# A routed expert layer on one core: slots found in two steps, scales through TensorE, tile 0 gathered like the others

**Profiler page.** How to read it: one execution, slowest core, us unless ns; L and a number is a source line. 1 busy time by engine, 2 the same in 40 slices (tenths; PEclk the granted TensorE clock), 3 DMA queues, 4 the chain that set the end, 5 groups by cost and what they waited for, 6 DMA issues and landing times.

```text
span 54.5 us, 1509 instructions
## 1 busy us (share of the span) xinstructions
PE 46.8 (86%) x470; PEld 45.0 (82%) x470; DVE 33.6 (62%) x187; ACT 24.4 (45%) x87; POOL 28.0 (51%) x52
## 2 busy tenths in 40 slices
PE   1999999999999996996979999999999998994000
PEld 1999997899999994995959999999999996983000
DVE  0009996447489699899982625976696596472000
ACT  4602556679366397076934043552354154510000
POOL 4700796000005900393377777777777777573730
PEclk9999999999999999999999999999999999999999
DMA  0398259999999999436802367732011112111110
GB/s 0 110 305 177 33 117 403 311 309 355 395 316 297 319 286 316 86 25 132 231 28 52 78 228 264 255 75 52 25 52 34 41 48 60 48 51 44 43 46 18
DMA packets 11099, 8.26 MB, mean 152 GB/s; under 512 B 2468, under 2 KB 9263, under 8 KB 11085
## 3 DMA queue, kind: packets, MB, share of 16 engines
q1 hardware_dynamic: 9880, 6.66, 43.2%
q0 software_dynamic: 608, 1.16, 8.0%
q10 hardware_dynamic: 597, 0.28, 1.8%
HBM read 6.22 MB, written 1.22 MB: 136 GB/s over the span
## 4 chain that ended last, share of the span: by engine, by line
PE 68%; DVE 14%; issue 7%; POOL 5%; DVEq 1%; POOLq 0%
PE bank L1001 17%; PE bank L1027 14%; PE bank L859 8%; PE bank L895 4%; PE bank L936 4%; PE bank L1012 4%; PE bank L985 4%; DVE top_at L649 2%; POOL out L361 2%; POOL rstd L322 2%; PE bank L992 2%; PE bank L942 2%; PE bank L928 2%; PE bank L889 2%; PE bank L873 1%
## 5 line engine op out<-in xcount | busy, mean ns | idle before, releaser
L859 PE MATMUL bank<-ones_bf 128*128 128x128 bf16 x166 | 12.3, 242 | 1.2 <-POOL ones_bf L302 1.2
L859 PEld LDWEIGHTS bank<-ones_bf 128*128 128x128 bf16 x166 | 11.6, 110 | 1.3 <-POOL ones_bf L302 1.2
L361 POOL DMA_INDIRECT out<-y_sb,dst_row x10 | 9.9, 986 | 4.3 <-DVE y_sb L806 2.1
L1027 PE MATMUL bank<-w_sb,hT 128*128 128x128 f32 (+1 forms) x80 | 10.9, 277 | 0.3 <-issue 0.2
L356 POOL DMA_INDIRECT gat<-token_rows,src_row x9 | 8.9, 987 | 4.2 <-issue 2.1
L1027 PEld LDWEIGHTS bank<-w_sb,hT 128*128 128x128 f32 x80 | 9.8, 192 | 0.7 <-issue 0.7
L322 POOL TENSOR_TENSOR rstd<-varp,half 128x4 f32<-128x4 f32 x4 | 4.2, 1044 | 11.2 <-DVE varp L615 7.9
L789 DVE TENSOR_SCALAR hT<-bank,b1T 128x128 f32<-128x128 f32 x20 | 6.1, 346 | 4.3 <-PE bank L1001 4.3
L483 ACT ACTIVATE hT<-bank,b1T 128x128 f32<-128x128 f32 x20 | 6.3, 368 | 3.0 <-PE bank L1001 2.2
L1001 PE MATMUL bank<-xsT,w_sb 128*128 128x128 f32 x56 | 7.3, 276 | 0.0
L1001 PEld LDWEIGHTS bank<-xsT,w_sb 128*128 128x128 f32 x56 | 6.7, 192 | 0.0
(11 more groups left out here) (151 smaller groups left out, 79.2 us busy)
## 6 DMA issues: line engine op xcount, KB each, us to landing
w_sb<-in_L_ffn_w SPq DMA_DIRECT2D x9, 256.0 KB, 6.1
w_sb<-in_L_ffn_w SPq DMA_DIRECT2D x1, 1024.0 KB, 8.6
w_sb<-in_L_ffn_w SPq DMA_DIRECT2D x1, 768.0 KB, 5.0
w_more<-w_sb SPq DMA_DIRECT2D x3, 256.0 KB, 3.1
token_rows<-rows SPq DMA_DIRECT2D x2, 272.0 KB, 6.0
x_sb<-in_x SPq DMA_DIRECT2D x2, 256.0 KB, 3.5
b_wide<-in_L_ffn_b SPq DMA_DIRECT2D x1, 512.0 KB, 8.8
out<-y_sb,dst_row POOLq DMA_INDIRECT x10, 2.5
```

The costliest lines, as they stand in the source:

```text
L361: pool.indirect_dma_start(out_dram, bass.IndirectOffsetOnAxis(dst_row[:, j:j + 1], 0), y_sb[:, j, :], None, bounds_check=N - 1, oob_is_err ...
L859: pe.matmul(to[:, 0:P], ones_bf[:, :], ones_bf[:, :], start=True, stop=True)
L1027: ins = pe.matmul(y_bank[j % 2][:, 0:D], hT[:, j % 2, c], w2_of(j, e, c), start=j > 0 and c == 0, stop=c == C - 1)
```

**Starting point.**

| what | value |
|---|---|
| times of three runs | 58.62, 58.28, 56.64 us (median 58.28) |
| profiled execution: its own time, its span | 56.27 us, 54.5 us |
| PE busy | 46.8 us (86%) |
| DVE busy | 33.6 us (62%) |
| POOL busy | 28.0 us (51%) |
| ACT busy | 24.4 us (45%) |
| granted TensorE clock | full in all 40 slices |
| chain that ended last, by engine | PE 68%, DVE 14%, issue 7%, POOL 5% |

**Task.**

```python
x = x + _L0_xattn_ref(_layernorm(x), ctx, Wq, bq, Wk, bk, Wv, bv)
# then, with x normalized again as xf, and added to x:
scores = softmax(xf @ gate_w + gate_b)
topk_s, topk_i = top_k(scores, 2)
wf = dispatch of topk_s to the columns topk_i           # tokens x 8 experts
for i in range(8):
    wi = wf[:, i:i + 1]
    h = relu(xf * wi @ w1[i] + b1[i])
    y = h @ w2[i] + b2[i]
    out = where(wi > 0, y, out)
```

**Modification.** The slots of own tiles are found first: a token whose rank is below 128 is in the own tile of its expert, so those one-hots (`own_token`) need no tile counts. The late tiles' slots follow in a matmul between the layers of tile 0. A token's scale is split into three bf16 parts and brought to its slot by a matmul, so the stored rows hold mean and variance in the extra columns, which `bn_aggr` writes there, and two stores from ScalarE's queue replace three from SP's. Tile 0 is gathered. Tokens are numbered as in the output, so that the slot gives the output row too. One-hots: VectorE seven and GpSimd one, instead of three, two on ScalarE and three on GpSimd.

```diff
-        WARM_START, WARM_CTX, WARM_WQ, WARM_ROUTER, WARM_RANK = 28, 9, 5, 80, 44
+        WARM_START, WARM_CTX, WARM_WQ, WARM_ROUTER, WARM_RANK, WARM_SLOT = 28, 9, 5, 80, 28, 60
...
-            sp.wait_ge(means_ready, B)
-            sp.wait_ge(rows_ready, 1)
-            sp.dma_start(rows_store[:, :, EXT:], rows[:, :, :, EXT:]...).then_inc(rows_stored, 16)
+            sp.wait_ge(rows_stored, 16 * B)
...
+            pool.tensor_tensor(chosen_token[:, :, :], chosen[:, 0:T, 1:], token[:, :]..., ALU.mult).then_inc(chosen_token_ready, 1)
...
+            pool.tensor_tensor(scale[:, :], weighted[:, :], inv_esum[:, :], ALU.mult).then_inc(scale_ready, 1)
+            step(pool.tensor_copy(scale_part[:, :, 0], scale[:, :]))
...
+            step(pool.tensor_tensor(scale_part[:, :, 1], scale[:, :], scale_part[:, :, 0], ALU.subtract))
...
-            for j in GATHERED_FIRST:
+            for j in range(S):
+                gather(j)
+            pool.wait_ge(late_src_ready, 1)
+            for j in range(S, RING):
                 gather(j)
...
+            for b in range(B):
+                act.wait_ge(x1_ready, 2 * (b + 1))
+                act.wait_ge(var_ready, B + b + 1)
+                act.dma_start(rows_store[b], rows[:, b].rearrange("p i c -> p (i c)")).then_inc(rows_stored, 16)
...
+            dve.scalar_tensor_tensor(out=own_token[:, :, :], in0=over_e(rtok[:, :], S), scalar=float(P), in1=chosen_token[:, :, :],
+                                     op0=ALU.is_lt, op1=ALU.mult).then_inc(own_token_ready, 1)
+            dve.wait_ge(lo_ready, 1)
+            for t in range(T - POOL_HOT):
+                ins = dve.tensor_scalar(lo_hot[:, t, :], lo_iota[:, :], lo[:, t:t + 1], None, ALU.is_equal)
+            ins.then_inc(dve_hot_ready, 1)
...
+            dve.wait_ge(own_ps, 1)
+            dve.tensor_scalar(src_row[:, 0:S], own_slot, -1.0, 0.0, ALU.add, ALU.max).then_inc(src_ready, 1)
+            dve.wait_ge(parts_ready, 1)
+            dve.wait_ge(own_ready, 1)
+            dve.tensor_tensor(own_scale[:, :, :, :], own..., scale_part..., ALU.mult).then_inc(own_scale_ready, 1)
...
+            late_hits()
+            scale_rows(0)
+            add_b2(0)
...
-            pe.wait_ge(hot_ready, 1)
+            pe.wait_ge(own_token_ready, 1)
+            pe.wait_ge(dve_hot_ready, 1)
             pe.wait_ge(pool_hot_ready, 1)
-            pe.wait_ge(act_hot_ready, ACT_HOT)
             for t in range(T):
-                ins = pe.matmul(bank[3][:, 0:2 * J], lo_hot[:, t, :], hit[:, t]..., start=t == 0, stop=t == T - 1)
-            ins.then_inc(slot_ps, 1)
-            pe.wait_ge(centred_ready, T)
-            for k, t in enumerate(FIRST_ORDER):
...
-                ins = pe.matmul(xsT_bank[0][:, 0:P], centred[:, t, :], first_hot[:, t, :], start=k == 0, stop=k == T - 1)
-            ins.then_inc(xsT_ps, 1)
+                ins = pe.matmul(own_slot, lo_hot[:, t, :], own_token[:, t], start=t == 0, stop=t == T - 1)
+            ins.then_inc(own_ps, 1)
+            pe.wait_ge(own_scale_ready, 1)
+            for t in range(T):
+                ins = pe.matmul(own_slot_scale..., lo_hot[:, t, :], own_scale[:, t]..., start=t == 0, stop=t == T - 1)
+            ins.then_inc(own_scale_ps, 1)
+            keep_warm(WARM_SLOT, bank[0])
...
                 if j == 0:
-                    bring_home(HOME_ORDER[:HOME_EARLY])
+                    turn_x(0)
                     layer1(0)
-                    bring_home(HOME_ORDER[HOME_EARLY:])
+                    late_slots()
                     layer2(0)
+                    late_scales()
                 elif j == 1:
                     turn_x(2)
                     layer1(1)
```

More of the change, by code:

```diff
@@ L87, in xattn_moe_kernel @@
         e_iota = sb("e_iota", [P, E])
-        j_iota = sb("j_iota", [P, J])
+        j_iota = sb("j_iota", [P, T])
         j_less_e = sb("j_less_e", [1, T, E])
@@ L108, in xattn_moe_kernel @@
         rows = sb("rows", [P, B, I, ROW])
-        stats2, mv2, varp2, rstd2 = (sb("stats2", [P, T, 6]), sb("mv2", [P, T, 2]), sb("varp2", [P, T]),
-                                     sb("rstd2", [P, T]))
+        stats2, varp2, rstd2 = sb("stats2", [P, T, 6]), sb("varp2", [P, T]), sb("rstd2", [P, T])
         zr = sb("zr", [P, T, E])
@@ L126, in xattn_moe_kernel @@
         moved = sb("moved", [P, T])
-        lo_f, away = sb("lo_f", [P, T]), sb("away", [P, T, P], F16)
-        hit = sb("hit", [P, T, 2, J], F16)
+        chosen_token, own_token = sb("chosen_token", [P, T, S], F16), sb("own_token", [P, T, S], F16)
+        own, own_scale = sb("own", [P, T, S]), sb("own_scale", [P, T, 3, S], BF16)
+        hit, hit_token = sb("hit", [P, T, T]), sb("hit_token", [P, T, T], F16)
+        hit_scale = sb("hit_scale", [P, T, 3, T], BF16)
+        scale, scale_part, scale_rest = sb("scale", [P, T]), sb("scale_part", [P, T, 3], BF16), sb("scale_rest", [P, T])
+        slot_scale = sb("slot_scale", [P, J])
         lo_hot = sb("lo_hot", [P, T, P], F16)
         src_row, dst_row = sb("src_row", [P, J], U32), sb("dst_row", [P, J], U32)
-        emptyv = sb("emptyv", [P, J])
-        row_int, part_p, part_b, part_i, part_pb = (sb(n, [P, J], I32) for n in ("row_int", "part_p", "part_b", "part_i", "part_pb"))
-        part_ie = sb("part_ie", [P, J])
+        empty = sb("empty", [P, J])
         b2_wide = sb("b2_wide", [P, E, D])
[L136 to L139, removed]
         gat = sb("gat", [P, J, ROW])
@@ L169, in xattn_moe_kernel @@
         pick_ready, weight_ready, esum_ready = sem("pick_ready"), sem("weight_ready"), sem("esum_ready")
[L170 to L174, removed]
+        lo_ready, dve_hot_ready, pool_hot_ready = sem("lo_ready"), sem("dve_hot_ready"), sem("pool_hot_ready")
+        chosen_ready, rank_ps, chosen_token_ready, scale_ready, parts_ready = (sem(n) for n in (
+            "chosen_ready", "rank_ps", "chosen_token_ready", "scale_ready", "parts_ready"))
+        rows_stored = sem("rows_stored")
+        own_token_ready, own_ps, own_scale_ready, own_scale_ps = (sem(n) for n in (
+            "own_token_ready", "own_ps", "own_scale_ready", "own_scale_ps"))
+        hit_token_ready, late_ps, hit_scale_ready, late_scale_ps = (sem(n) for n in (
+            "hit_token_ready", "late_ps", "hit_scale_ready", "late_scale_ps"))
         src_ready, dst_ready, table_ready = sem("src_ready"), sem("dst_ready"), sem("table_ready")
-        neg_mean_ready, centred_ready, own_scale_ready = sem("neg_mean_ready"), sem("centred_ready"), sem("own_scale_ready")
-        act_first_ready, dve_first_ready = sem("act_first_ready"), sem("dve_first_ready")
-        own_mask_ready, act_home_ready, dve_home_ready = sem("own_mask_ready"), sem("act_home_ready"), sem("dve_home_ready")
+        late_src_ready = sem("late_src_ready")
+        own_ready = sem("own_ready")
         gathered = [sem(f"gathered{k}") for k in range(RING)]
@@ L190, in xattn_moe_kernel @@
         x_dram = x.rearrange("b (p i) d -> b p i d", i=I)
-        rows_store = rows_dram.rearrange("(p t) c -> p t c", t=T)
+        rows_store = rows_dram.rearrange("(b p i) c -> b p (i c)", b=B, i=I)
         out_dram = out.rearrange("b s d -> (b s) d")
@@ L227, in xattn_moe_kernel @@
         HALF = C // 2
-        POOL_HOT, ACT_HOT = 3, 2
-        GATHERED_FIRST = list(range(1, RING))
+        POOL_HOT = 1
         def landed(j):
-            return 16 * (j // RING + (1 if j % RING else 0))
-        ACT_FIRST, DVE_FIRST, FIRST_ORDER = (3, 4, 1, 2), (0, 5, 6, 7), (3, 0, 4, 1, 5, 2, 6, 7)
-        ACT_HOME, DVE_HOME, HOME_ORDER, HOME_EARLY = (0, 1, 2, 3), (4, 5, 6, 7), (0, 1, 4, 2, 5, 3, 6, 7), 3
-        WARM_START, WARM_CTX, WARM_WQ, WARM_ROUTER, WARM_RANK = 28, 9, 5, 80, 44
+            return 16 * (j // RING + 1)
+        own_slot, own_slot_scale = bank[3][:, 0:S], bank[6][:, 0:3 * S].rearrange("p (k j) -> p k j", k=3)
+        late_slot, late_slot_scale = bank[1][:, 0:T], bank[1][:, T:4 * T].rearrange("p (k j) -> p k j", k=3)
+        WARM_START, WARM_CTX, WARM_WQ, WARM_ROUTER, WARM_RANK, WARM_SLOT = 28, 9, 5, 80, 28, 60
         block = ctx.enter_context(nc.Block())
@@ L259, in _ @@
                          .to_broadcast([P, E * D])).then_inc(b2_loaded, 16)
-            for b in range(B):
-                sp.wait_ge(x1_ready, 2 * (b + 1))
-                sp.dma_start(rows_store[:, b * I:(b + 1) * I, 0:EXT], rows[:, b, :, 0:EXT]).then_inc(rows_stored, 16)
-            sp.wait_ge(means_ready, B)
-            sp.wait_ge(rows_ready, 1)
-            sp.dma_start(rows_store[:, :, EXT:], rows[:, :, :, EXT:].rearrange("p b i c -> p (b i) c")).then_inc(rows_stored, 16)
+            sp.wait_ge(rows_stored, 16 * B)
             sp.dma_start(w1_sb[:, 0], w1[0]).then_inc(expert0_loaded, 16)
@@ L331, in _ @@
             pool.memset(chosen[:, T, :], 0.0)
[L332 to L336, removed]
+            for tensor, pattern, base, step_p in ((lo_iota, [[1, P]], 0, 0), (e_iota, [[1, E]], 0, 0), (j_iota, [[1, T]], S, 0),
```

(178 more changed lines are left out.)

41 lines of the change are left out of this document (6 added, 35 removed).

**Outcome.** The edit cost 1.9% of the run time.

The changed kernel takes 57.96 us (median of 6 runs, 57.72 to 59.86), the kernel before 57.85 us (median of 6, 56.54 to 58.62). The ratio is 1.019, 95% interval 1.012 to 1.026: slower by 1.2 to 2.6 per cent, so whether by more or less than 2 per cent stays open.

The account below looks back on a forecast made before the run. The prediction took TensorE, full from 32.0 us, to bound the kernel, so the start of tile 1's layer 1 moves the end. Its terms gave -0.4 to +0.7 us; weighed against the earlier times' spread: no change, 58.3 us, range 56.6 to 59.7.

Parts of the forecast that it names:

- What bounds the kernel: From the 32.0 us mark TensorE is full; what happens ahead of tile 1's layer 1 moves the end by as much.
- The first gather starts near 25.0 us, as soon as its source rows are cast: On GpSimd after routing: one-hots end at 24.2 to 24.6 us, slots 0.36 and the cast follow, gather near 25.0.
- A gather takes 2.94 us to the scaling of its rows: Tile 0's new gather: priced at 2.94 us from start to scaling; rows there near 27.9 us, scaled at 28.3.
- The warming holds TensorE to 29.4 us, a microsecond after the rows are ready: Ahead of tile 0's turn: sixty warming matmuls after the scale matmuls take 3.6 us, keeping TensorE busy to 29.4.
- The strongest way to slower: Between first tiles: warming to 29.6 us, late routing stalls turns half a microsecond more, 59.6 us; over 2% slower had 0.25.
- From the turn to tile 1's layer 1, 3.2 us: On TensorE: turn and copy, layer 1 (0.9), late slots 0.36, layer 2 (1.0), late scales 0.36; tile 1 near 32.6 us.
- The third store's removal frees the gathers, 1.7 us sooner: On the gathers' path: without the third store GpSimd starts 1.7 us sooner, cancelling its one gather more.
- The sum, -0.4 to +0.7 us: Tile 1's layer 1 near 31.6 us if gather bound, near 32.6 with the warming, against 32.02 before.
- the spread of the three times: Three earlier times spread over 2.0 us, median near their top; weighed against the shift to forecast no change.
- The forecast of no change, 58.3 us: Whole kernel: 58.3 us, range 56.6 to 59.7; within 2% had chance 0.48, faster 0.27, slower 0.25.

**Why the kernel became 1.9 per cent slower, and what the prediction had of it.**

The main cause is the gather of tile 0. Tile 0's layer 1 starts the row of tiles, and it had needed no transfer: TensorE collected its rows in about 2 us. Now it waits for GpSimd from its release to the gather's start (0.86 us), for the gather (3.31 us), for the scaling (0.46 us), the turn and the copy. In the old kernel with only this part changed, layer 1 of tile 1 started at 33.63 instead of 32.02 us; in the changed kernel with only this part undone, at 32.16 instead of 33.27 us. Of the 1.41 us by which the last scatter came later, the gather is 1.01 to 1.53 us and the new routing from 0.40 us lost to 0.12 us won, depending on which of the two is put in first.

What the earlier routing won mostly fell off the path. Before, the first gather was that of tile 1: its rows were scaled from 29.71 us on, and TensorE turned them at 31.36 us, in the midst of tile 0's layer 2. So starting that gather 0.9 us earlier could bring nothing: with tile 0 collected in the changed kernel it started 0.82 us earlier, and layer 1 of tile 1 came no sooner (32.16 against 32.02 us). Only with tile 0's own gather does it matter, and then what the routing wins (0.36 us at layer 1 of tile 1) is smaller than the gather's price.

- *What bounds the kernel.* The prediction said that the end moves with the start of tile 1's layer 1. Right within 0.3 us: that start came 1.25 us later, the last scatter 1.41 us.
- *The first gather starts near 25.0 us, as soon as its source rows are cast.* The step that failed. The source rows were ready as forecast, at 24.97 us, but the gather started at 25.87: the 0.86 us from GpSimd's release to the start was left out. It could have been read in the profile of before, where the first gather started 0.92 us after the cast of its source rows (25.85 to 26.77 us) and a scatter 0.80 us after the result it waited for (47.13 to 47.93 us).
- *A gather takes 2.94 us to the scaling of its rows.* Mis-sized: 3.34 us after the change. The 2.94 us were tile 1's; tile 0's rows took 0.4 us more from the start to the landing, with the old routing too. Together with the late start this put the scaled rows at 29.66 us instead of 28.3.
- *The warming holds TensorE to 29.4 us, a microsecond after the rows are ready.* Wrong way round: it ended at 28.99 us, TensorE then idled 0.81 us for the rows, and with 44 instead of 60 warming matmuls the turn started at the same 29.8 us. Two errors cancelled: the forecast was a turn at 29.4, 0.4 us early, for a reason that wasn't there. That the turn was forecast so nearly is luck.
- *The strongest way to slower: VectorE's late routing stalls the turns by half a microsecond more.* Not seen: from 30.45 us to layer 1 of tile 1 TensorE's chain has no gap.
- *From the turn to tile 1's layer 1, 3.2 us.* It took 3.47 us. Layer 1 of tile 0, begun after a wait, counts 1.16 us in the chain instead of 0.9; the two late groups of matmuls counted 0.18 and 0.19 us there, not 0.36 each; and the turns of the next two tiles, 0.27 us together, were left out.
- *The third store's removal frees the gathers, 1.7 us sooner.* The first gather came only 0.90 us sooner, and its source rows came 0.88 us sooner. The trace of before names the third store as what released the gather, but no hold by it shows: with the store the gather started 0.92 us after the cast of the source rows (0.91 in the old kernel with tile 0 gathered), without it 0.90 us. The store had landed by then, 0.45 us ahead of the gather in the old kernel with tile 0 gathered (26.07 to 26.52 us).
- *The sum, -0.4 to +0.7 us, set against the spread of the three times.* Its upper end is 0.1 us above what its terms give (32.6 less 32.02). Measured were +1.25 us, so even the upper end was short by half a microsecond, and weighing the spread against it took away more. The forecast of no change, 58.3 us, kept the time within its range, and the ratio of 1.019 within the 2 per cent to which it gave the best chance, but the slowdown is beyond the noise. That the median, 57.96 us, lies near 58.3 is luck: the forecast rested on the median of three times that lay 2 us apart.

The Trainium skill, page "Perfetto Trace Analysis", section "DMA Instruction — SWDGE (GPSIMD)", says that the profile's interval of a transfer issued by GpSimd ends when its descriptors are written, not when the data has moved. The trace agrees: the gather's instruction took 1.24 us, its rows landed 3.31 us after its start. Whoever prices such a gather by the instruction alone is 2.07 us short.

**What to carry to other kernels.**

Here the first tile of the pipeline paid the gather's whole latency; the later tiles hid theirs, TensorE waiting for none of them. Before replacing on-chip work by a gather at such a place, add up the whole way: from the engine's release to the start of the transfer, from there to the landing, and on to the first use. And before speeding up what feeds a transfer, look how long its data lies waiting: here 1.3 us, so an earlier start by 0.9 us was worth nothing by itself.

**What the runs showed of the hardware.**

- An indirect transfer on GpSimd starts late after what it waited for. In all six profiled kernels the first gather began 0.90 to 0.92 us after the cast of its source rows ended, and a scatter that waited for its result 0.79 to 0.80 us after it. That isn't GpSimd's start as such: in the changed kernel a one-hot on GpSimd began 0.11 us after VectorE's `lo` (22.93 to 23.04 us). Between gathers back to back lay only 0.30 us. What fills the longer time isn't shown.
- TensorE's granted clock fell after a gap of 1.70 us with 44 warming matmuls ahead of it, in one profiled execution: not in the gap but 0.8 us after work had begun again, from 2.4 to 1.2 GHz, until about 34 us. Layer 1 of tile 0 took 1.95 instead of 1.16 us. With 60 warming matmuls and a gap of 0.81 us it stayed full in the profiled execution, and likewise with 68 of them and a gap of 1.15 us in the old kernel with tile 0 gathered. The Trainium skill, page "TensorE: Matmul & The Clock Gate", section "Part 1: The HAM clock gate", says that the clock is set by how busy the array has been; these runs fit that, but don't prove it. Warming matmuls that end well before the work they bridge to may thus cost time, though they hold nothing.
